# The order of the sixteen transfers of an adjacency chunk in a two-layer graph network

## The diff under test

Before, the four transfers of a quarter of rows (v) go out one after the other, with the quarters of columns in the order 0, 2, 1, 3. After it, there are four turns; in each the quarter of rows runs through 0, 2, 1, 3, and the quarter of columns runs through the same list, begun one place later in each turn. So the sixteen pairs (v, q) are the same, and each transfer differs in both from the one ahead of it. Sizes, addresses, places and semaphores of each transfer are unchanged.

```diff
         def load_chunk(gp, g, c, place):
-            for v in range(QD):
-                for q in (0, 2, 1, 3):
+            for turn in range(QD):
+                for v, q in zip((0, 2, 1, 3), [(0, 2, 1, 3)[(turn + i) % QD] for i in range(QD)]):
                     gp.dma_start(araw[R * q:R * q + R, place, U * v:U * v + U],
                                  adj_v[q, :, g // 2, g % 2, v, :, c]).then_inc(a_first_in[place], DMA)
```

## What the kernel has to compute

```
# x: (4096, 128) fp32, adj: (4096, 4096) fp32, symmetric support, not symmetric values
h = relu(layernorm(x))
# first layer, with L(A, h) = d * (A @ (d * h)), d = 1 / sqrt(rowsum(A))
z = leaky_relu(L(adj, h) @ W1 + b1, 0.1)
S = exp(-sqrt(max(|zi|^2 + |zj|^2 - 2 zi.zj, 0) + 1e-10) / 2)
S = S where it is among the 4 largest of its row, else 0
x = x + L(S + adj, h) @ W2 + b2
# second layer
h = relu(layernorm(x))
out = x + h @ W_self.T + (adj @ h) @ W_neigh.T + b
```

## Baseline

| What | Value |
|---|---|
| Time, median of 3 runs | 1201.14 us (1200.95 to 1207.99) |
| The profiled execution's own time | 1185.06 us |
| Its span | 1182.9 us |
| TensorE busy | 930.3 us, 79% of the span |
| VectorE busy | 871.7 us, 74% |
| GpSimd busy | 686.6 us, 58%, of which the issues of adjacency transfers 382.1 us |
| Chunk transfers | 704 of 128 KB, issued from 3.8 to 471.6 us |
| First product of the distances | 518.76 us |

### Its profile

One profiled execution on the slowest core, in us unless ns is written; L12 is line 12 of the kernel. 1 busy time (PEld: TensorE's weight loads), 2 busy tenths in 40 slices (PEclk: granted clock), 3 DMA queues, 4 the chain that ended last, 5 costly groups with the idle time before them and its releaser, 6 DMA issues.

```text
span 1182.9 us, 12674 instructions
## 1 busy us (share of the span) xinstructions
PE 930.3 (79%) x3394; PEld 585.4 (49%) x3394; DVE 871.7 (74%) x976; ACT 572.8 (48%) x1175; POOL 686.6 (58%) x1103
## 2 busy tenths in 40 slices
PE   0146338359668779669999999978999995999998
PEld 0123114224334334246766666435656664888886
DVE  2648559658778999647999998627586776888884
ACT  2453525356422221147777778424333453676763
POOL 9999888878774667004555565667777764100000
PEclk9987578588889898879999999998999997999999
DMA  9999999999999999729666667998888985899992
GB/s 208 288 301 300 308 338 348 361 365 381 368 370 335 332 327 354 268 88 379 255 258 248 257 230 266 395 410 300 312 343 319 396 338 190 338 377 377 378 387 87
DMA packets 98749, 369.09 MB, mean 312 GB/s; under 512 B 21264, under 2 KB 34320, under 8 KB 73872
## 3 DMA queue, kind: packets, MB, share of 16 engines
q1 hardware_dynamic: 51696, 258.43, 56.0%
q0 software_dynamic: 40960, 103.87, 30.5%
q10 hardware_dynamic: 6048, 6.29, 1.6%
HBM read 244.78 MB, written 123.73 MB: 312 GB/s over the span
## 4 chain that ended last, share of the span: by engine, by line
PE 34%; POOL 11%; issue 8%; DVE 5%; DMA 3%; ACT 1%; POOLq 0%; DVEq 0%; ACTq 0%
POOL zt_lo L611 9%; PE ps L1359 6%; PE ps L1360 5%; PE ps L1361 5%; PE ps L1377 5%; PE ps L1378 5%; PE ps L1379 5%; PE ps L1356 2%; DMA araw<-in_adj_dram 1%; DVE araw L930 1%; PE ps L1268 1%; DVE bmax L1060 1%; PE ps L1256 1%; POOL araw L387 1%; DVE tr L930 1%
## 5 line engine op out<-in xcount | busy, mean ns | idle before, releaser
L387 POOL DMA_DIRECT2D araw<-in_adj_dram x704 | 382.1, 551 | 86.6 <-DVE tr L930 40.7
L1201 DVE TENSOR_TENSOR araw_r<-araw,tr_r 128x512 fp32r<-128x512 f32 (+1 forms) x200 | 215.6, 1137 | 74.8 <-ACT tr_r L813 68.2
L813 ACT ACTIVATE tr_r<-araw 128x2048 fp32r<-128x2048 f32 x92 | 173.4, 1910 | 81.2 <-issue 34.9
L611 POOL DMA_INDIRECT zt_lo<-neighbour_table,idx_st x128 | 148.0, 1156 | 48.5 <-issue 44.4
L759 ACT ACTIVATE araw<-ps,nsq 128x1024 f32<-128x1024 f32 x128 | 142.3, 1116 | 55.2 <-PE ps L1361 48.1
L1268 PE MATMUL ps<-tr,ys 128*128 128x512 f32 x256 | 131.0, 663 | 28.5 <-DVE ys L937 24.5
L657 ACT ACTIVATE ps<-araw 128x256 f32<-128x256 f32 x304 | 111.5, 367 | 81.4 <-DMA araw<-in_adj_dram 80.7
L930 DVE STREAM_TRANSPOSE tr<-araw 128x2048 f32<-128x2048 f32 x32 | 123.2, 3872 | 30.0 <-DMA araw<-in_adj_dram 26.4
L1386 PE MATMUL ps<-araw,ys 128*128 128x512 f32 x288 | 129.8, 606 | 2.9 <-ACT ys L804 2.6
L1377 PE MATMUL ps<-araw_r,zt_hi 128*128 128x512 f32 x256 | 101.7, 397 | 14.7 <-DVE araw_r L1201 14.7
L1359 PE MATMUL ps<-zt_lo,zs_hi 128*128 128x512 f32 x256 | 108.4, 423 | 0.0
(11 more groups left out here) (164 smaller groups left out, 1494.8 us busy)
## 6 DMA issues: line engine op xcount, KB each, us to landing
araw<-transposed SPq DMA_DIRECT2D x128, 1024.0 KB
araw<-in_adj_dram POOLq DMA_DIRECT2D x704, 128.0 KB, 17.4
keys_scratch<-araw SPq DMA_DIRECT2D x96, 512.0 KB
transposed<-tr SPq DMA_DIRECT2D x32, 1024.0 KB, 8.6
transposed<-unit_zt_hi SPq DMA_DIRECT2D x8, 1024.0 KB, 8.7
transposed<-unit_zt_lo SPq DMA_DIRECT2D x8, 1024.0 KB, 8.4
transposed<-unit_sq_rows SPq DMA_DIRECT2D x8, 1024.0 KB, 9.7
transposed<-araw SPq DMA_DIRECT2D x8, 1024.0 KB, 5.9
```

The costliest lines, as they stand in the source:

```text
L387: gp.dma_start(araw[R * q:R * q + R, place, U * v:U * v + U], adj_v[q, :, g // 2, g % 2, v, :, c]).then_inc(a_first_in[place], DMA)
L611: gp.indirect_dma_start(out=gath[:, i, u, k, :], out_offset=None, in_=table, in_offset=bass.IndirectOffsetOnAxis(ap=idx_st[:, i, u * TOPK ...
L813: act.activation(ring_hi[:, place % TSLOTS], ring[:, j], ACT.Copy).then_inc(hi_done, 1)
L1201: ins = v.tensor_tensor(ring_lo[:, j, u], ring[:, j, u], ring_hi[:, place % TSLOTS, u].bitcast(F32), ALU.subtract)
```

## On the chip

The kernel now needs 1.8% more time.

The kernel became slower: 1206.57 us against 1193.43 us for the kernel before (medians of 42 runs each), a ratio of 1.0175 with a 95% interval of 1.0139 to 1.021. The ratios and intervals in this document count only the fast runs of each kernel, those within 1.5% of its fastest, and so they are not the quotients of the medians beside them, which are over all runs (here 1.011, 13.1 us). The profiled execution after has a span of 1201.2 us, against 1182.9 us: 18.3 us more. The execution profiled before took 8.4 us less than its kernel's median and the one after 3.2 us less, so about 5 of the 18.3 us are scatter.

What follows compares the result with a forecast made beforehand. The prediction took the DMA engines to bound the adjacency stage, with issue time unchanged and the read rate moving by less than 3%, under 9 us. Taking a gain of 2 us, it forecast 1199 us, with a range of 1180 to 1221 us.

Steps and rivals of the forecast that it cites:

- The stage is bound by the DMA engines from 100 us on: Adjacency reading stage, to about 490 us: DMA engines busy throughout from 100 us, share 1.03, no compute engine is.
- GpSimd's issue time stays: Issuing of the chunk transfers: the same 704 transfers of 128 KB, 550 ns each, should cost GpSimd the same.
- Nearly all of a change of the read rate lies on the path: Adjacency reads: one per cent of their DMA time is 3 us, nearly all on the path to the end.
- The sum: Adjacency reads: all 704 transfers, 92 MB, hold about 299 us of DMA time.
- the size of the change of rate: Adjacency reads: about 35 in flight, both orders mix all quarters, so rate changes under 3%, under 9 us either side.
- The way to the other side that I named: Adjacency reads: if nearness in HBM helped, rate 6% lower adds 18 us, about 1219 us; slower by over 1%: 0.25.
- a gain of 2 us: Adjacency reads: the change of read rate was taken as a 2 us gain for the whole kernel.
- One term: Stage from 0 to about 490 us: the prediction said the adjacency is read once there.

Runs made afterwards that it cites:

- the halves in pairs: Against the kernel before: quarters of columns taken as 0, 1, 2, 3 instead of 0, 2, 1, 3, row order kept; 1213.52 us against 1186.02, ratio 1.0233.

## Afterwards

### Why the prediction was wrong

The kernel became slower, 1206.57 us against 1193.43 (medians of 42 runs). The main cause: the new order lets two neighbouring transfers write the same half of the 128 partitions, four times in a chunk of sixteen, where the old order alternated between the halves without a break. The adjacency reads then run slower, 275 GB/s against 309 from 100 to 350 us, and the stage that they bound ends some 16 us later. With every neighbour differing in rows and columns as in the change, but with the halves of the partitions alternating throughout, the kernel took 1183.76 us against 1186.02, a ratio of 0.9975 (0.9925 to 1.0024): the loss is gone. With the old order of rows and the quarters of columns as 0, 1, 2, 3, eight such neighbours of sixteen, it took 1213.52 us, a ratio of 1.0233 (1.0146 to 1.0319).

- The stage is bound by the DMA engines from 100 us on: this held where the loss arose. From 100 to 350 us they are busy throughout in both traces (share 1.03), and slower reads went into the time. In the first 100 us GpSimd's issues are nearly without a pause (97.9 and 97.8 us busy), and there the read rate fell only from 253 to 247 GB/s.
- GpSimd's issue time stays: this held. It was busy 382.1 us with the 704 issues in both traces. Its idle time before them grew from 86.6 to 105.4 us, by 18.8 us, and the last issue moved by just that, from 471.6 to 490.4 us.
- Nearly all of a change of the read rate lies on the path: this held. The packets of the adjacency reads took 337.2 us of the engines against 317.4, 19.8 us more; the last issue came 18.8 us later, the first product of the distances, the stage behind the reads, 15.8 us later, and the profiled span grew by 18.3 us. The sum had 299 us for all these reads, at the 309 GB/s of the middle stretch; the 317.4 us measured are 6% more, as the reads run slower before and behind that stretch (253 and 292 GB/s).
- The step that failed was the size of the change of rate. I reasoned that some 35 transfers are in flight, that over such a window both orders mix all quarters of rows and columns, and that the rate would so move by less than 3%. From 100 to 350 us it fell by 11%, and over all 704 transfers their packet time grew by 6.2%. What counted was not the mix over a window but what stands next to each other: all kernels here mix the quarters fully in every chunk, and their read rates are 305 to 309 GB/s where no neighbours share a half, 275 and 285 where 4 of 16 do, and 263 where 8 do. I looked at the order as a question of the memory that is read and never asked where the data land.
- The way to the other side that I named had nearly the right size by luck and the wrong cause. I took a loss of nearness in HBM, four neighbours reading 4 KB of the same rows, for the danger, with 18 us; the medians differ by 13.1 us and the profiled spans by 18.3. With the new order on the reading side alone, and the old one for the writes, the kernel took 1182.12 us against 1186.02, a ratio of 0.9991 (0.9933 to 1.0049): that nearness brought nothing that could be measured. With the new order on the writing side alone it took 1204.18 us, a ratio of 1.0118 (0.9995 to 1.0241), and the read rate fell to 285 GB/s.
- That 1199 us lies so near the measured 1206.57 is luck too: it stood on 1201.14 us for the kernel before, from three runs, where 42 runs give 1193.43. The change forecast was a gain of 2 us, and the change measured is a loss.
- One term was stated loosely: the adjacency is not read just once, as twelve of the chunks are read again (704 transfers are 44 chunks, and the matrix has 32). The sum used 704 and does not suffer.

The Trainium skill has a rule that bears on this, on its page "SBUF — State Buffer", in the section "Door 1: The DMA port swizzle": partitions 0 to 63 are reached through one set of eight ports and 64 to 127 through the other eight, so that a write to either half alone has half of the ports. By that rule a transfer to 32 partitions uses eight of the sixteen ports. The traces agree in the order of the rates, 305 to 309 GB/s without neighbours in the same half, 275 and 285 with four and 263 with eight; no run here shows the ports themselves. That a transfer works on one set of ports while the next works on the other is argued from these rates and not shown. What stays open is how the loss comes about inside the engines, and why eight such neighbours cost 31.1 us of the read queue's packet time and not twice the 21.2 us of four.

### What to carry to other kernels

When a chunk goes out in transfers that each cover only a part of the partitions, the order of the transfers is a matter of where they land: keep neighbours in different halves of the partitions, at the turns of the loops too, and write out the list of pairs to see it. Judge a DMA-bound stage by GB/s and by the packet time of each queue, not by the DMA share, which stood at 1.03 before and after. In this kernel the order decided up to 2.3% of the time, and it did so where many transfers were in flight at once (some 20 us from issue to landing). To tell the reading from the writing side of a transfer order, permute one of them alone.

### What was unexpected in the hardware

- The same 704 transfers of 128 KB, issued at the same 551 ns each, took from 309.9 to 347.1 us of the DMA engines' packet time (12% more) by their order alone, in one profiled execution of each order.
- Neighbours in the order of reading that jump to another quarter of the rows, at least 256 rows of 16 KB away in HBM, cost nothing measurable: 309 GB/s in both orders while the writes kept theirs.
- The stores of transposed units, on another queue of the same engines, kept their rate while the reads slowed: 411 GB/s before, 406 after the change and 406 with the halves in pairs (31.46 MB in 31.0% of 250 us).
